# Small inputs packed and started on two queues, one value head moved into the recurrence, and three reorderings

### Which function is being tuned?

```python
xa = _ln(x, ln1_w, ln1_b)
sx = jnp.concatenate([state[:, 1:2] - xa[:, :1], xa[:, :-1] - xa[:, 1:]], axis=1)
xxx = jnp.tanh((xa + sx * maa_x) @ maa_w1).reshape(b, l, 5, DM)
xxx = jnp.einsum('blfd,fde->blfe', xxx, maa_w2)
xm = xa[:, :, None] + sx[:, :, None] * (maa_stack + xxx)
xk, xw, xv, xr, xg = (xm[:, :, j] for j in range(5))
w = jnp.exp(-jnp.exp(time_decay + jnp.tanh(xw @ td_w1) @ td_w2)).reshape(b, l, h, s_)
r, k, v = xr @ Wr.T, xk @ Wk.T, xv @ Wv.T; g = jax.nn.silu(xg @ Wg.T)
def step(s, rkvw):
    a = k_t[..., :, None] * v_t[..., None, :]
    out = jnp.einsum('bhi,bhij->bhj', r_t, u * a + s)
    return (a + w_t[..., :, None] * s, out)
...
# then, for each of two layers, 16 heads of width 128, with one more key and value (bias_k, bias_v)
kh = (kv_in @ wk + bk).reshape(b, t, H, K)
vh = (kv_in @ wv + bv).reshape(b, t, H, K)
weights = jax.nn.softmax(logits, axis=-1)
ctx = jnp.einsum('bhqt,bthk->bqhk', weights, vh).reshape(b, q_len, H * K)
x = res + ctx @ wo + bo
```

### What does the change do?

- x is loaded in two halves, one on each of two queues, ahead of all else; the 1/E matrix is written by VectorE in place of being loaded; `vec` and `small` become one transfer (`rows`), `mix1` and `td1` another, and the norm vectors travel with `cols`.
- Value head 2 is made in the recurrence, and value head 1 in the place that head 2 had. The bias matmul of an early value head comes last and not first; for head 0 it stands behind the rank products.
- VectorE prepares the selection and the value biases later in its order, GpSimd the key bias; shifts and blends go by halves.
- The first two split units are loaded behind the last `v_rep` transfer, and not beside pairs 30 and 31.
- At a turn between layers the last low part of the context comes ahead of a weight split; the first product behind a norm does all that needs only the high part (`h_hi`) first.

The arrays are packed on the host to fit. Cut to its core:

```diff
-UNIT_BESIDE = {30: 0, 31: 1}
+UNITS_BEHIND = 2
...
-    const = sb("const", [P, 4, P])
-    ident = const[:, 3, :]
-    cols = sb("cols", [P, 4 * HEADS + FC])
+    const = sb("const", [P, 3, P])
+    ident = const[:, 2, :]
+    ones_e = sb("ones_e", [P, P])
...
+    def prepare_key_bias(pool):
+
+        pool.wait_ge(cols_loaded, 16 * 3)
+        nc.gpsimd.tensor_tensor(k_bias[:, :], k_base, k_gone, ALU.subtract).then_inc(k_bias_set, 1)
+
     def prepare_biases(dve, v_rows, v_diff):
 
         dve.wait_ge(cols_loaded, 16 * 3)
-        nc.vector.tensor_tensor(k_bias[:, :], k_base, k_gone, ALU.subtract).then_inc(k_bias_set, 1)
...
-            else:
-                pe.wait_ge(sel_ready, 1)
-                pe.wait_ge(v_bias_lo, 1)
-            nc.tensor.matmul(V_B, pair_sel[:, pair, :], v_bias[:, :], start=True, stop=False)
-        mm = nc.tensor.matmul(V_B, ctx[:, c, s * L:s * L + L], early(unit)[:, c * 2 * K:c * 2 * K + 2 * K],
-                              start=False, stop=c == C - 1)
-        if c == C - 1:
-            mm.then_inc(v_mm, 1)
+        nc.tensor.matmul(V_B, ctx[:, c, s * L:s * L + L], early(unit)[:, c * 2 * K:c * 2 * K + 2 * K],
+                         start=c == 0, stop=False)
+        if c == C - 1 and u:
+            early_value_bias(pe, u)
+
+    def early_value_bias(pe, u):
+
+        if u == 0:
+            pe.wait_ge(sel_ready, 1)
+            pe.wait_ge(v_bias_lo, 1)
+        nc.tensor.matmul(V_B, pair_sel[:, u // 2, :], v_bias[:, :], start=False, stop=True).then_inc(v_mm, 1)
...
+    rows = sb("rows", [P, NVEC * C + SMALL_ALL])
+    vec, small = rows[:, 0:NVEC * C].rearrange("p (v c) -> p v c", c=C), rows[:, NVEC * C:]
...
-    PRODUCTS = C * (3 + 2 * len(RECUR_HEADS))
+    PRODUCTS = C * (4 + 2 * len(RECUR_HEADS))
...
-        sp.dma_start(x[:, :, :], ins.x).then_inc(x_loaded, 16)
+        sp.dma_start(x[:, 0:2, :], ins.x[:, 0:2, :]).then_inc(x_loaded[0], 16)
         sp.dma_start(kv_raw, ins.ctx).then_inc(s.kv_loaded, 16)
         s.load_early(sp, 0)
         s.load_early(sp, 1)
-        for dst, src in ((mix1[:, :, :], ins.mix1), (mix2[:, :], ins.mix2), (mix2g[:, :], ins.mix2g),
-                         (td1[:, :, :], ins.td1), (td2[:, :], ins.td2)):
+        for dst, src in ((mix1_td1[:, :, :], ins.mix1_td1), (mix2[:, :], ins.mix2), (mix2g[:, :], ins.mix2g),
+                         (td2[:, :], ins.td2)):
             sp.dma_start(dst, src).then_inc(mix_const_loaded, 16)
...
-            elif p in UNIT_BESIDE:
-                s.load_unit(sp, UNIT_BESIDE[p])
+        for n in range(UNITS_BEHIND):
+            s.load_unit(sp, n)
...
+        act.dma_start(x[:, 2:4, :], ins.x[:, 2:4, :]).then_inc(x_loaded[1], 16)
+        act.dma_start(rows[:, :], ins.rows).then_inc(rows_loaded, 16)
         act.dma_start(const[:, :, :], ins.const).then_inc(s.const_loaded, 16)
+        act.dma_start(s.cols[:, :], ins.a_cols).then_inc(s.cols_loaded, 16)
         act.dma_start(v_rows[0:PAIRS, :, :], ins.v_rows).then_inc(s.cols_loaded, 16)
         act.dma_start(v_rows[s.LOW:s.VB, :, :], ins.v_rows).then_inc(s.cols_loaded, 16)
-        act.dma_start(s.cols[:, :], ins.a_cols).then_inc(s.cols_loaded, 16)
-        act.dma_start(vec[:, :, :], ins.r_vec).then_inc(vec_loaded, 16)
-        act.dma_start(small[:, :], ins.small).then_inc(small_loaded, 16)
...
-        s.key_out(act, 0)
-        for c in range(C):
+        for c in range(C):
+            if c == 2:
+                s.key_out(act, 0)
             act.wait_ge(t_normed, c + 1)
             nc.scalar.activation(xa[:, c, :, 1:L + 1], seqs(t_cen, c), ACT.Identity, bias=col(V_LN1B, c),
                                  scale=col(V_LN1W, c)).then_inc(t_affine, 1)
-        s.early_value_out(act, 0)
         s.key_out(act, 1)
-        s.early_value_out(act, 1)
         act.wait_ge(rank_mm, 1)
         nc.scalar.activation(th, BB[0], ACT.Tanh).then_inc(rank_tanh, 1)
         act.wait_ge(rank_mm, 2)
         nc.scalar.activation(th_g, BB[1][0:DM, :], ACT.Tanh).then_inc(rank_tanh, 1)
+        s.early_value_out(act, 0)
         s.key_out(act, 2)
         act.wait_ge(td_mm, 1)
         nc.scalar.activation(tw, BB[0][0:DD, :], ACT.Tanh).then_inc(td_tanh, 1)
-        s.early_value_out(act, 2)
+        s.early_value_out(act, 1)
...
+        nc.vector.memset(ones_e, 1.0 / E).then_inc(warm_ready, 1)
+
+        for loaded in x_loaded:
+            dve.wait_ge(loaded, 16)
+        dve.wait_ge(t_mean, 1)
+        for c in range(C):
+            nc.vector.tensor_tensor(t_cen[:, c, :], x[:, c, :], T_MEAN_B, ALU.subtract).then_inc(t_centered, 1)
         s.prepare_selection(dve, pair_col)
-        dve.wait_ge(x_loaded, 16)
-        dve.wait_ge(t_mean, 1)
-        for c in range(C):
-            nc.vector.tensor_tensor(t_cen[:, c, :], x[:, c, :], T_MEAN_B, ALU.subtract).then_inc(t_centered, 1)
-        s.prepare_biases(dve, v_rows, v_diff)
-        dve.wait_ge(vec_loaded, 16)
+        dve.wait_ge(rows_loaded, 16)
         dve.wait_ge(t_dev, 1)
         nc.vector.reciprocal(t_std, t_std).then_inc(t_rstd, 1)
         dve.wait_ge(t_rstd, 1)
...
             nc.vector.tensor_tensor(t_cen[:, c, :], t_cen[:, c, :], t_std, ALU.mult).then_inc(t_normed, 1)
         dve.wait_ge(t_prev, 1)
 
-        dve.wait_ge(s.v_bias_lo, 1)
-        dve.wait_ge(s.sel_ready, 1)
-        for c in range(C):
-            dve.wait_ge(t_affine, c + 1)
-            shift(seqs(sx, c), xa[:, c, :, :]).then_inc(t_shifted, 1)
-        for c in range(C):
-            dve.wait_ge(t_shifted, c + 1)
-            blend(mix_x, seqs(sx, c), xa, V_MAAX, c).then_inc(mix_in, 1)
+        for half in (range(0, 2), range(2, 4)):
+            for c in half:
+                dve.wait_ge(t_affine, c + 1)
+                shift(seqs(sx, c), xa[:, c, :, :]).then_inc(t_shifted, 1)
+            for c in half:
+                dve.wait_ge(t_shifted, c + 1)
+                blend(mix_x, seqs(sx, c), xa, V_MAAX, c).then_inc(mix_in, 1)
+        s.prepare_biases(dve, v_rows, v_diff)
 
         for n, f in enumerate(MIXES):
-            if n == 2:
+            if n == 1:
+                dve.wait_ge(s.v_bias_lo, 1)
+                dve.wait_ge(s.sel_ready, 1)
...
+            if n < 4 * C:
+                if n == 3 * C:
+                    pe.wait_ge(proj_out, 5 * C)
+                s.early_value(pe, 2, ctx, n % C)
+                return
+            n -= 4 * C
...
         keep_clock(4)
-        pe.wait_ge(s.const_loaded, 16)
-        pe.wait_ge(x_loaded, 16)
-        average(T_MEAN_B, x, None, t_mean)
+        pe.wait_ge(warm_ready, 2)
+        for c in range(C):
+            pe.wait_ge(x_loaded[c // 2], 16)
+            mm = nc.tensor.matmul(T_MEAN_B, ones_e, x[:, c, :], start=c == 0, stop=c == C - 1)
+        mm.then_inc(t_mean, 1)
         keep_clock(3)
         average(T_VAR_B, t_sq, t_squared, t_var)
-        early_head(0)
-        early_head(1)
-
-        pe.wait_ge(mix_const_loaded, 16 * 5)
+        for product, u in ((s.early_key, 0), (s.early_value, 0), (s.early_key, 1)):
+            for c in range(C):
+                product(pe, u, ctx, c)
+
+        pe.wait_ge(mix_const_loaded, 16 * 4)
...
+        s.early_value_bias(pe, 0)
         head_part(s.early_key, 2, 0)
...
-                head_part(s.early_value, 2, 0)
+                head_part(s.early_value, 1, 0)
...
             if n:
                 context_low(n * H - 2)
-            s.split_low(dve, *STEPS[STEP_AT[("turn", n)] - 1][0])
             if n:
                 context_low(n * H - 1)
+                s.split_low(dve, "head", n * H - 1)
                 values_out(behind_context)
                 add_out(n - 1, o_mm, n * H)
                 values_out(behind_output)
+            else:
+                s.split_low(dve, *STEPS[STEP_AT[("turn", n)] - 1][0])
...
+            if norm is None:
+                order = [(c, a, b) for c in range(C) for a, b in PARTS]
+            else:
+                order = [(c, a, 0) for c in range(C) for a in range(2)] + [(c, 0, 1) for c in range(C)]
+            for n, (c, a, b) in enumerate(order):
                 if norm is not None:
-                    pe.wait_ge(h_lo, norm * C + c + 1)
-                for i, (a, b) in enumerate(PARTS):
-                    mm = nc.tensor.matmul(dst, wp[a][:, off + c * P:off + c * P + P], src[b][:, c, 0:width],
-                                          start=c == 0 and i == 0, stop=c == C - 1 and i == len(PARTS) - 1)
+                    pe.wait_ge((h_hi, h_lo)[b], norm * C + c + 1)
+                mm = nc.tensor.matmul(dst, wp[a][:, off + c * P:off + c * P + P], src[b][:, c, 0:width],
+                                      start=n == 0, stop=n == len(order) - 1)
```

More of the change, by code:

```diff
@@ L218, in weights_and_keys @@
     x = sb("x", [P, C, T])
-    const = sb("const", [P, 4, P])
-    ident = const[:, 3, :]
-    cols = sb("cols", [P, 4 * HEADS + FC])
+    const = sb("const", [P, 3, P])
+    ident = const[:, 2, :]
+    ones_e = sb("ones_e", [P, P])
+    cols = sb("cols", [P, 4 * HEADS + FC + (ATT + 1) * 3 * C])
```

(85 more changed lines are left out.)

6 lines of the change are left out of this document (removed).

### What does the profiler show before the change?

One profiled execution on the slowest core, in us unless ns is written; L12 is line 12 of the kernel. 1 busy time (PEld: TensorE's weight loads), 2 busy tenths in 40 slices (PEclk: granted clock), 3 DMA queues, 4 the chain that ended last, 5 costly groups with the idle time before them and its releaser, 6 DMA issues.

```text
span 427.7 us, 7290 instructions; the slowest of 8 cores (420.7 to 427.7 us)
## 1 busy us (share of the span) xinstructions
PE 406.0 (95%) x2714; PEld 358.7 (84%) x2714; DVE 296.1 (69%) x582; ACT 216.2 (51%) x525; POOL 25.7 (6%) x30
## 2 busy tenths in 40 slices
PE   5999999999888899999999999988999999999996
PEld 4867887766656478889899999987899999989996
DVE  1744289999996547817578676856687787589732
ACT  1615143221232333714676766765777877579631
POOL 0000035341310000000000000000000000000000
PEclk9999999999999899999999999999999999999999
DMA  7999666687658211212234334542143433714401
GB/s 191 316 329 315 215 186 200 201 213 209 211 155 208 103 51 49 93 56 65 85 106 149 111 130 152 191 152 100 49 149 103 145 130 121 240 54 153 143 2 49
DMA packets 20945, 62.87 MB, mean 147 GB/s; under 512 B 2352, under 2 KB 3504, under 8 KB 20912
## 3 DMA queue, kind: packets, MB, share of 16 engines
q1 hardware_dynamic: 20272, 61.91, 46.4%
q10 hardware_dynamic: 640, 0.51, 0.6%
HBM read 61.36 MB, written 1.05 MB: 146 GB/s over the span
## 4 chain that ended last, share of the span: by engine, by line
PE 70%; DVE 13%; DMA 9%; ACT 3%; issue 3%; POOL 1%; DVEq 0%; POOLq 0%
PE psum L1499 16%; PE psum L1448 14%; PE psum L959 11%; DMA r_v_rep<-v_home 7%; PE psum L1465 4%; PE psum L1484 3%; PE psum L441 3%; PE psum L426 3%; PE psum L410 3%; PE psum L457 2%; PE psum L968 2%; DMA const<-in_const 2%; DVE r_inflow L820 2%; DVE r_sx L830 2%; DVE w_lo L338 2%
## 5 line engine op out<-in xcount | busy, mean ns | idle before, releaser
L338 DVE TENSOR_TENSOR w_lo<-raw,w_hi 128x1024 fp32r<-128x1024 f32 x60 | 72.6, 1221 | 10.6 <-ACT w_hi L332 7.2
L332 ACT ACTIVATE w_hi<-raw 128x1024 fp32r<-128x1024 f32 x60 | 62.2, 1055 | 0.0
L1448 PE MATMUL psum<-a_h_hi,w_hi 128*128 128x256 f32 (+1 forms) x192 | 57.7, 301 | 2.2 <-DVE a_h_lo L342 1.1
L1499 PE MATMUL psum<-a_c_hi,w_hi 128*128 128x256 f32 x192 | 54.6, 285 | 1.8 <-DVE a_c_lo L342 1.6
L1448 PE MATMUL psum<-a_h_hi,w_lo 128*128 128x256 f32 (+1 forms) x192 | 54.2, 282 | 0.0
L1448 PE MATMUL psum<-a_h_lo,w_hi 128*128 128x256 f32 (+1 forms) x192 | 54.2, 282 | 0.0
L1499 PE MATMUL psum<-a_c_lo,w_hi 128*128 128x256 f32 x192 | 54.1, 282 | 0.0
L1499 PE MATMUL psum<-a_c_hi,w_lo 128*128 128x256 f32 x192 | 53.8, 280 | 0.0
L441 PE MATMUL psum<-r_ctx,whole 128*128 128x256 f32 x160 | 42.4, 395 | 0.0
L1448 PEld LDWEIGHTS psum<-a_h_hi,w_hi 128*128 128x128 f32 x192 | 36.4, 189 | 4.0 <-issue 1.6
L457 PE MATMUL psum<-raw,r_ctx 128*128 128x256 f32 x160 | 39.5, 383 | 0.0
(11 more groups left out here) (179 smaller groups left out, 831.4 us busy)
## 6 DMA issues: line engine op xcount, KB each, us to landing
raw<-in_weights SPq DMA_DIRECT2D x78, 512.0 KB, 3.9
whole<-in_weights SPq DMA_DIRECT2D x18, 512.0 KB, 13.1
r_v_rep<-v_home SPq DMA_DIRECT2D x32, 256.0 KB
x<-in_x SPq DMA_DIRECT2D x1, 512.0 KB, 7.3
r_ctx<-in_ctx SPq DMA_DIRECT2D x1, 512.0 KB, 8.6
v_home<-r_gate SPq DMA_DIRECT2D x4, 128.0 KB
out<-x SPq DMA_DIRECT2D x2, 256.0 KB, 2.1
r_mix<-in_mix SPq DMA_DIRECT2D x1, 320.0 KB, 10.9
```

The source lines that it names most:

```text
L332: nc.scalar.activation(w_high[slot][:, :], raw[slot][:, :], ACT.Copy).then_inc(w_hi, 1)
L338: nc.vector.tensor_tensor(w_low[slot][:, :], raw[slot][:, :], w_high[slot][:, :].bitcast(F32), ALU.subtract).then_inc(w_lo, 1)
L1448: mm = nc.tensor.matmul(dst, wp[a][:, off + c * P:off + c * P + P], src[b][:, c, 0:width], start=c == 0 and i == 0, stop=c == C - 1 and i ...
L1499: mm = nc.tensor.matmul(out_bank(c), wp[a][:, PIECE + c * P:PIECE + c * P + P], src[b][:, :], start=first and c % 2 == 0 and i == 0, stop= ...
```

### What were the times without the change?

| | |
|---|---|
| time, median of 3 runs | 434.18 us (433.69 to 436.55) |
| profiled execution, its own time | 429.46 us |
| its span on the slowest core (cores: 420.7 to 427.7) | 427.7 us |
| TensorE busy / weight load / VectorE / ScalarE / GpSimd | 95% / 84% / 69% / 51% / 6% |
| x<-in_x, 512 KB, issue to landing | 7.3 us |
| const<-in_const, 256 KB, issue to landing | 7.5 us |
| raw<-in_weights, 512 KB, in the median | 3.9 us |

### Did it help?

The kernel now needs 1.1% less time.

The changed kernel took 430.75 us in the median of its five runs, against 434.18 us before; the ratio is 0.9894 with a 95% interval of 0.9858 to 0.9930, about 4.6 us less. Two of its five runs, 444.73 and 449.85 us, had one die at a lower clock and are left out of the ratio. In a later session, with mean clocks of 0.998 to 1.000, the same comparison gave 0.9903 (0.9880 to 0.9925): 4.1 us less.

What follows compares the result with a forecast made beforehand. TensorE was taken to set the end nearly everywhere the change acts, with its opening moving all behind it. Terms 2.0 + 1.8 + 2.5 + 1.5 = 7.8 us, less 0.8 held back: 434.2 - 7.0 = 427.2 us, range 423.5 to 431.0.

Steps and rivals of the forecast that it cites:

- Start: Opening: without the 1/E matrix and with x halved on both queues, about 512 KB must land instead of 768 KB; 2.0 us.
- Value head 2: Opening: its four products and bias product, about 2.2 us, leave TensorE; counted 1.8 us, nothing added in the recurrence.
- Last pair: Last pair's rows queue behind a 512 KB unit load, VectorE waits 3.51 us; with units behind, 2.5 us.
- Turns: Waits for `a_c_lo` (1.6 us) and `a_h_lo` (1.1 us) shrink, partly returning as weight-split waits; 1.5 us.
- The 0.8 us held back for stalls: Reordered opening: 0.8 us subtracted from the summed gain of 7.8 us for new stalls.
- The rival: Recurrence paced by its transfers and queued weights, start waited away, late inputs stall 2 us; about 435 us, no separate chance.

### Why was the prediction right in direction and too high in size?

**The outcome.** The forecast was 427.2 us, 7.0 us less, with a range of 423.5 to 431.0. Measured were 430.75 us and a ratio of 0.9894, about 4.6 us less, and 0.9903 when both kernels were timed again in a later session. The direction was right, and the time lies just inside the range. The "faster by over 1%" that was given 0.78 is met by the first ratio and just missed by the second.

**The main cause.** The gain comes from two parts of the change. The three late reorderings (the two unit loads behind the last value rows, the last low part of the context ahead of the weight split, the high part first behind a norm), put alone on the kernel before, gave 0.9941, or 2.5 us. All the rest, the changes of the opening with the packing and value head 2, gave 0.9966, or 1.5 us. Their product is 0.9907, and the whole change measured 0.9903; each of the three measured ratios has an interval of 0.2 to 0.3% to either side. The opening was forecast to give 3.8 us, less 0.8 us for stalls, and it gives so little because its lead is waited away ahead of the recurrence. The rank products begin about 2.7 us sooner than before (18.4 against 21.1 us, medians of the cores), the value rows are stored 2.5 us sooner (40.7 against 43.2), yet the first repeated rows are issued at 49.5 us against 49.7, and the first inflow product starts at 55.6 against 55.9. In the first pair of traces 3.3 us at the rank products were 1.3 us at the issue of the rows and nothing at the first read-out (70.9 us in both), there with a lower clock in the changed kernel. The store stands in one queue behind the weight loads, and the DMA engines are 90% busy or more up to 46 us. With four weight loads moved away from ahead of the store, and nothing else changed, the rows were issued at 44.4 us, on the core looked at VectorE's wait of 1.82 us before the first inflow product was gone, and the first read-out came 1.4 us sooner. That shows what sets the issue of the rows. It does not show that the lead can be had: that kernel had lost the 1.4 us again at its last read-out and measured 0.9934, 1.3 us slower than the changed one, with overlapping intervals.

**Step by step.**

- *Start, 2.0 us, from the halved x and the written 1/E matrix: this step failed.* Its size at the start was right. With x as one transfer and the matrix loaded again, the mean products began 2.1 us later (7.0 against 5.0 us, medians), but that kernel measured 0.9909, within 0.3 us of the changed one, and its first inflow product and last read-out came at the same time (55.6 and 138.4 us). The step held that TensorE carries an earlier start through to the end "almost without a break"; on the profiled core the chain leaves it for 3.0 us at 28.6 us, for VectorE. It followed the chain to the rank products and not the value rows through the queue of SyncE, where the lead ends. Part of it was lost earlier still. In the traces of the changed kernel TensorE waited 0.8 to 1.7 us in the opening until ScalarE emptied a key bank: that step stands behind the first steps of the norm, which need the reciprocal, and on most cores the reciprocal waited for the selection and its late `const`. With `const` loaded first again, the wait was still 0.9 us on every core, so that much is ScalarE's order alone. On most cores TensorE also waited, up to 1.5 us, for the first weights of an early head.
- *Value head 2, 1.8 us: not resolved.* The estimate of its products was a little high: the products of such a head took 1.73 us together and its bias product 0.32 us, which is 2.05 us and not 2.2. With the head put back in the opening the ratio was 0.9943 in place of 0.9903, or 1.7 us, but the intervals overlap, and beside another variant of the changed kernel in its own session it lost 0.8 us. The forecast saw this as a lead carried out of the opening. The traces show 2.1 us of it at the value store (42.8 against 40.7 us) and 0.5 us at the first read-out (70.3 against 69.8); the 1.8 us between the medians at the last one (140.2 against 138.4) are less than the 4 us by which the cores of one kernel differ there. That the recurrence had room on TensorE for the added products agrees with all traces: from first to last read-out it took 70.1 us before and 68.6 us in the changed kernel.
- *Last pair, 2.5 us: the wait was that of the slower cores.* VectorE waited 3.51 us for the last value rows on the slowest core. In the same window of the same trace three of the eight cores didn't wait at all and four waited 2.1 us or more. With the late reorderings alone the last read-out came 0.8 us sooner in the median (139.0 against 139.8), and the wait for these rows did not vanish: it reached 2.4 us. But the kernel's time is that of its slowest core, and the latest last read-out was at 143.9 and 142.9 us in the two traces of the kernel before, 139.8 with the late reorderings alone, and 140.9 and 140.6 in the two of the changed kernel. These are single executions, so the term's own size stays open. Together with the turns it was forecast at 4.0 us, and 2.5 us were measured.
- *Turns, 1.5 us: right mechanism, somewhat oversized.* With the late reorderings alone the stretch behind the last read-out fell from 279.5 to 278.5 us; on top of the opening's changes it fell by 0.7 us (278.5 to 277.8). The wait for the context's low part fell from 1.6 to 0.7 us. The waits for the low part of the normed input (1.1 us, and 0.5 us at a second place) came back as a wait of 1.4 us for its high part.
- *The 0.8 us held back for stalls* was about the size of the wait for the key bank, and did not count the queue.

**The rival.** The forecast named as its strongest way to the other side that the recurrence takes its pace from its own transfers and the weight loads in the same queue, so that the earlier start is waited away, and that late small inputs stall the first heads by 2 us. The first happened. The second happened in part: TensorE waited 0.8 to 1.7 us for the key bank, of which about 0.9 us were ScalarE's order and not late inputs. They took the start's share but could not turn the result, since the late reorderings gave 2.5 us by themselves and the products added to the recurrence did not lengthen it.

**The clock is not the cause.** In the first trace of the changed kernel core 0 was granted 0.84 to 0.87 between 40 and 70 us, where the trace before had 1.00, and the two read alone suggest that a lower clock ate the gain. In a session where the changed kernel had 0.998 to 1.000 the ratio was the same (0.9903 against 0.9894). The lower clock did cost the changed kernel about 3.3 us behind the last read-out (281.1 against 277.8 us). That the ratio stayed suggests that the timed runs of the kernel before had it in the first session too; their clock is not on record.

**What stays open.** The stretch behind the last read-out is also 1.0 us shorter with the opening parts alone (278.5 against 279.5 us), with TensorE's waits there unchanged. The traces tell how it is made up: about 0.8 us is spread over the products, which are the same ones and follow each other a little more closely. The last 350 of them, back to back at full clock, take 42.22 to 42.25 us on every core without the opening's changes, and 41.77 to 41.84 us on every core with them outside the first session. The reason is not known. So nearly 1 us of the opening's 1.5 us may have nothing to do with its lead. Nor was it tried to spread the moved weight loads so that the 1.4 us won at the first read-out survive to the last.

### What carries over to other kernels?

Follow a lead past the engine that wins it: list every transfer that the next stage waits for, with its queue and what is queued ahead of it. Here 2.5 us won on TensorE were 0.2 us at the issue of the next stage's rows, because the store before them shared a queue with weights that were not urgent. And a wait removed is not yet time won: with the queue thinned the rows came 5.0 us sooner and the kernel was no faster. A wait read on the slowest core has to be looked up on the others before its whole length is counted, and when an engine's order is changed, what it now does ahead of a short step that another engine waits for has to be checked too.

### What was not expected of the hardware?

- One kernel, unchanged, took 434.18 us in one session, 429.00 in a second and 427.76 in a third, a difference of 1.5% that is larger than the effect studied. The last two carry the same chip number. Only ratios taken within a session were usable, and even there two samples of this kernel stood 0.4% apart.
- A stretch of lower granted clock can be a matter of the session: the changed kernel showed mean clocks of 0.973 to 0.987 in the first and 0.998 to 1.000 in the third.
- A long wait ahead of the last value rows was often followed by half the clock. Over the traces of all kernels ten cores waited 2.1 us or more there, and on eight of them the granted clock fell to 0.50 for 3.4 us or more between 137 and 146 us; the row below is of core 0 of the kernel before (us, busy time and count of each engine, granted clock, DMA share, GB/s). On no core that waited less did it fall so there. From the last inflow product to the last read-out these eight took 5.46 to 6.82 us, and all others 5.13 to 5.45. Why two of the ten kept their clock is not known.

```profile
139.00:143.00 4.00, 4.00 (x17) 2.08 (x16) 1.49 (x3) 0.38 (x1) 0.00 (x0) 0.57 0.21 84
```

- Mean products of identical shape, x8 in the timeline, took between 1.89 and 3.78 us depending on the core, in the first 10 us of all kernels. Where the record of the clock reaches back so far, the clock goes with it: on one core of the kernel before, 0.51 was granted from 8 to 11 us, and its mean products, begun at 7.36 us, took 3.16 us. Cores of one kernel start their rank products up to 2.5 us apart (20.4 to 22.9 us before), and are still 2.0 us apart when the rows are issued (50.1 to 52.1 us).
